# Image columns of the exponentials transposed by TensorE instead of a DMA, and rows h loaded once

## The diff under test

The seventh block gets a tile of its own (`pq`, transposed into `pti`). TensorE transposes it, through the identity, into 128 f16 columns behind the scores in the unit's own score bank, and VectorE copies it out. The DMA transposes the other six blocks. The rows h are loaded once, into one of five places (two in `hin`, three in the second expert's part of `stage`, unused until later), and stay there until the residual sum. The lists of all five engines are redone; the layernorm of a pair moves from the step before to the pair's own step.

```diff
-        hres = sb("hres", [P, 2, 2, D], F32, att)
-        pp = sb("pp", [P, NPB, 7, P], F16, att)
+        pp = sb("pp", [P, NPB, 6, P], F16, att)
+        pq = sb("pq", [P, NPB, P], F16, att)
-        pt = sb("pt", [P, NPB, 7, P], F16, att)
+        pt = sb("pt", [P, NPB, 6, P], F16, att)
+        pti = sb("pti", [P, NPB, P], F16, att)
...
+        sbanh = [b[:, :].bitcast(F16) for b in sps] + ptp
+        IC = 2 * 3 * SEQ
...
+        def h_in(p):
+            i = p % 5
+            if i < 2:
+                return hin[:, i, :, :]
+            c = 3 * FF + (i - 2) * 2 * D
+            return stage[:, 1, c:c + 2 * D].rearrange("p (j n) -> p j n", j=2)
...
             def scores(off, d):
...
                 wait(pe, "exd", 8 * p + 2 * d - 2)
+                if isb(p):
+                    wait(pe, "pie", 8 * (p - 2) + 2 * d - 2)
...
+            def turn_i(off, u):
+                p = s - off
+                if not live(p) or not isb(p):
+                    return
+                wait(pe, "pli", 8 * (p - 2) + u + 1)
+                wait(pe, "pie", 8 * (p - 2) + u + 1 - 4)
+                pe.transpose(sbanh[u % 4][:, IC:IC + P], pq[:, u % NPB, :], ident[:, :]).then_inc(S["pit"], 1)
...
             def pv(off, u):
...
                 if isb(p):
+                    wait(pe, "pie", 8 * (p - 2) + u + 1)
                     for w in range(2):
-                        pe.matmul(ops[:, z:z + 195].rearrange("p (r d) -> p r d", r=3), pt[:, u % NPB, 6, :],
+                        pe.matmul(ops[:, z:z + 195].rearrange("p (r d) -> p r d", r=3), pti[:, u % NPB, :],
                                   vi[:, j, :, w, g, :], start=w == 0, stop=False)
...
+            def evac_i(off, u):
+                p = s - off
+                if not live(p) or not isb(p):
+                    return
+                wait(v, "pit", 8 * (p - 2) + u + 1)
+                wait(v, "pvd", 8 * p + u + 1 - NPB)
+                v.tensor_copy(pti[:, u % NPB, :], sbanh[u % 4][:, IC:IC + P]).then_inc(S["pie"], 1)
...
             def cast_i(off, u):
...
-                wait(a, f"ptt{u // 2 % 2}", 16 * (turns(p, u) - 1))
+                wait(a, "pit", 8 * (p - 2) + u + 1 - NPB)
...
             def load_h(off):
...
-                wait(sp, "xna", 2 * (p - 1))
+                wait(sp, "h1d", p - 4)
                 wait(sp, "hin_ld", 16 * p)
-                sp.dma_start(hin[:, q, :, :], h_of(p)).then_inc(S["hin_ld"], 16)
-
-            def load_res(off):
...
-                sp.dma_start(hres[:, q, :, :], h_of(p)).then_inc(S["hres_ld"], 16)
+                sp.dma_start(h_in(p), h_of(p)).then_inc(S["hin_ld"], 16)
...
             def turn_p(off, v):
...
                 wait(sp, "pll", 8 * p + 2 * v + 2)
-                if isb(p):
-                    wait(sp, "pli", 8 * (p - 2) + 2 * v + 2)
                 wait(sp, "pvd", 8 * p + 2 * v + 2 - NPB)
                 sp.dma_start(pt[:, z:z + 2, :, :].rearrange("p u n c -> p (u n) c"), pp[:, z:z + 2, :, :].rearrange("p u n c -> p (u n c)"),
                              transpose=True).then_inc(S[f"ptt{v % 2}"], 16)
```

More of the change, by code:

```diff
@@ L522, in build @@
         p32 = sb("p32", [P, 2, 3, SEQ], F32, att)
-        pp = sb("pp", [P, NPB, 7, P], F16, att)
+        pp = sb("pp", [P, NPB, 6, P], F16, att)
+        pq = sb("pq", [P, NPB, P], F16, att)
         ph, pl = pp[:, :, 0:3, :], pp[:, :, 3:6, :]
-        pi = pp[:, :, 6, 0:6 * IT].rearrange("p n (r t c) -> p n t r c", r=3, t=2)
-        pt = sb("pt", [P, NPB, 7, P], F16, att)
+        pi = pq[:, :, 0:6 * IT].rearrange("p n (r t c) -> p n t r c", r=3, t=2)
+        pt = sb("pt", [P, NPB, 6, P], F16, att)
+        pti = sb("pti", [P, NPB, P], F16, att)
         ri = sb("ri", [P, 6], F32, att)
@@ L575, in build @@
         selt = sb("selt", [P, 4, NE, 8], F32, att)
-        names = """hin_ld hres_ld stat rst xna xnh x16r xtp xte pjd pjh pjl sd mxd exd phd phi pli pll ptt0 ptt1 pvd
+        names = """hin_ld stat rst xna xnh x16r xtp xte pjd pjh pjl sd mxd exd phd phi pli pll ptt0 ptt1 pit pie pvd
             rid ond ash asl att0 att1 wod h1d st2 l2r l2n l2h l2l x2p x2e rtd dld erd mhd cud cpd sld sldi dspi dsp outd vil0 vil1 vst
@@ L834, in step_pe @@
             if s < TAIL:
+                turn_i(2, 6)
+                scores(1, 0)
+                pv(2, 2)
+                item(1, 6)
+                turn_i(2, 7)
                 pv(2, 3)
@@ L838, in step_pe @@
                 item(1, 8)
+                merge(3, 0)
                 merge(3, 1)
                 pv(2, 4)
-                item(1, 9)
                 transpose_x(0)
                 pv(2, 5)
+                turn_i(1, 0)
+                turn_i(1, 1)
+                item(1, 9)
+                item(0, 0)
                 scores(1, 2)
-                item(0, 0)
-                item(0, 1)
                 pv(2, 6)
                 pv(2, 7)
+                item(0, 1)
+                turn_i(1, 2)
@@ L849, in step_pe @@
+                turn_i(1, 3)
+                count(4)
                 item(0, 2)
-                count(4)
                 scores(1, 3)
+                pv(1, 0)
+                transpose_r(3)
                 item(0, 3)
+                pv(1, 1)
                 item(0, 4)
-                transpose_r(3)
-                pv(1, 0)
-                pv(1, 1)
+                router(3)
+                turn_i(1, 4)
+                turn_i(1, 5)
                 item(0, 5)
-                router(3)
@@ L859, in step_pe @@
[L859 to L862, removed]
-            else:
[L864 to L869, removed]
+            else:
+                scores(1, 0); turn_i(2, 6); merge(3, 0); pv(2, 2); pv(2, 3); item(1, 6); turn_i(2, 7); item(1, 7)
+                scores(1, 1); pv(2, 4); pv(2, 5); turn_i(1, 0); item(1, 8); merge(3, 1); item(1, 9); turn_i(1, 1)
+                transpose_x(0); pv(2, 6); scores(1, 2); turn_i(1, 2); pv(2, 7); item(0, 0); turn_i(1, 3); count(4)
+                item(0, 1); scores(1, 3); item(0, 2); transpose_r(3); pv(1, 0); item(0, 3); pv(1, 1); router(3)
+                item(0, 4); item(0, 5); turn_i(1, 4); turn_i(1, 5); pv(1, 2); pv(1, 3); scores(0, 0); merge(2, 0)
+                turn_i(1, 6); turn_i(1, 7); merge(2, 1); scores(0, 1); pv(1, 4); pv(1, 5); turn_i(0, 0); item(0, 6)
+                turn_i(0, 1); item(0, 7); turn_i(0, 2); scores(0, 2); pv(1, 6); turn_i(0, 3); pv(1, 7); count(3)
+                scores(0, 3); transpose_r(2); pv(0, 0); pv(0, 1); turn_i(0, 4); router(2); item(0, 8); pv(0, 2)
+                turn_i(0, 5); pv(0, 3); merge(1, 0); merge(1, 1); item(0, 9); turn_i(0, 6); turn_i(0, 7); count(2)
@@ L933, in stats @@
                 for j in range(2):
-                    ch.done(v.bn_stats(bst[:, j, :], hin[:, q, j, :]), "bst")
+                    ch.done(v.bn_stats(bst[:, j, :], h_in(p)[:, j, :]), "bst")
             def aggr(off):
@@ L959, in norm_x @@
                 for j in range(2):
-                    v.tensor_scalar(xn[:, j, :], hin[:, q, j, :], mv[:, j, 0:1], rstd[:, j:j + 1], ALU.subtract, ALU.mult).then_inc(S["xna"], 1)
+                    v.tensor_scalar(xn[:, j, :], h_in(p)[:, j, :], mv[:, j, 0:1], rstd[:, j:j + 1], ALU.subtract, ALU.mult).then_inc(S["xna"], 1)
             def residual(off):
@@ L966, in residual @@
                 wait(v, "wod", 2 * p + 2)
-                wait(v, "hres_ld", 16 * (p + 1))
+                wait(v, "hin_ld", 16 * (p + 1))
                 wait(v, "outd", stored(p))
-                v.scalar_tensor_tensor(h1[:, :, :], po[:, 0:2 * D].rearrange("p (j n) -> p j n", j=2), 1.0 / WS, hres[:, q, :, :],
+                v.scalar_tensor_tensor(h1[:, :, :], po[:, 0:2 * D].rearrange("p (j n) -> p j n", j=2), 1.0 / WS, h_in(p),
                                        ALU.mult, ALU.add).then_inc(S["h1d"], 1)
@@ L1235, in step_dve @@
             if s < TAIL:
-                top_at(4)
[L1237 to L1240, removed]
+                place_img(6, 4)
+                norm(2, 0)
+                next_ids(5)
+                low(1, 4)
+                norm_x(0)
+                evac_i(2, 6)
+                low(1, 5)
+                rowmax(1, 0)
+                shift(4)
+                evac_i(2, 7)
+                low(1, 6)
+                place_img(6, 5)
@@ L1241, in step_dve @@
+                place_img(5, 2)
+                rowmax(1, 1)
+                keep_k(1)
+                total(4)
+                place_img(6, 6)
+                inv(2, 1)
+                top_at(4)
+                norm(2, 1)
+                inv_total(4)
+                low(1, 7)
+                rowmax(1, 2)
+                stats(-1)
                 chosen(4)
-                keep_k(1)
-                low(1, 7)
+                low(1, 8)
                 one_hot(4)
-                inv(2, 1)
@@ L1246, in step_dve @@
[L1246 to L1250, removed]
+                rowmax(1, 3)
+                residual(3)
+                shares(4)
+                stats2(3)
```

(220 more changed lines are left out.)

20 lines of the change are left out of this document (removed).

## What the kernel has to compute

```python
h = patch_embed(x)                       # (32, 16, 192)
h = concat([h, txt], axis=1)             # (32, 144, 192)
xn = layernorm(h)
Q, K, V = xn @ W_Q, xn @ W_K, xn @ W_V   # 12 heads of 64
p = softmax((Q @ K.T + causal_mask) / 8)
h = h + (p @ V) @ W_O
x2 = layernorm(h)
cw = top2_weights(softmax(x2 @ Wr), capacity=864)
h = h + sum_e cw[e] * (gelu(x2 @ w1[e] + b1[e]) @ w2[e] + b2[e])
```

## The kernel as it stood

| | |
|---|---|
| time, median of 3 runs | 773.08 us (771.11 to 773.2) |
| the profiled execution | 770.93 us, span 768.9 us |
| TensorE busy | 644.1 us, 84% of the span |
| VectorE busy | 555.7 us, 72% |
| ScalarE busy | 551.6 us, 72% |
| GpSimd busy | 504.3 us, 66% |
| granted TensorE clock, mean | 0.937 |

### Its profile

One profiled execution on the slowest core, in us unless ns is written; L12 is line 12 of the kernel. 1 busy time (PEld: TensorE's weight loads), 2 busy tenths in 40 slices (PEclk: granted clock), 3 DMA queues, 4 the chain that ended last, 5 costly groups with the idle time before them and its releaser, 6 DMA issues. The chain is left out here.

```text
span 768.9 us, 21760 instructions
## 1 busy us (share of the span) xinstructions
PE 644.1 (84%) x7947; PEld 522.4 (68%) x7947; DVE 555.7 (72%) x1612; ACT 551.6 (72%) x1347; POOL 504.3 (66%) x612
## 2 busy tenths in 40 slices
PE   2599297799999999998999989765419999999994
PEld 2599264588888788877788778654306777776774
DVE  6885356578999999997999979885445665555651
ACT  0977156699999888887899879763237777676770
POOL 7846513477778888988889887877541454454455
PEclk9799789899999999999999999997559999999998
DMA  8964539999989999998999888976126577766333
GB/s 287 235 171 94 166 66 156 148 162 174 157 160 166 164 174 163 180 169 154 166 159 188 173 151 150 172 125 121 45 55 154 122 160 156 155 117 107 57 35 36
DMA packets 286970, 110.55 MB, mean 144 GB/s; under 512 B 242350, under 2 KB 282011, under 8 KB 286608
## 3 DMA queue, kind: packets, MB, share of 16 engines
q1 hardware_dynamic: 275600, 98.42, 68.1%
q0 software_dynamic: 11264, 10.74, 8.4%
HBM read 34.29 MB, written 24.15 MB: 76 GB/s over the span
## 5 line engine op out<-in xcount | busy, mean ns | idle before, releaser
L1873 POOL DMA_INDIRECT out<-y,tok x56 | 89.3, 1594 | 106.2 <-DVE y L1846 105.3
L1531 POOL TENSOR_TENSOR pp<-p,pp 128x384 f16<-128x384 f32 x144 | 129.7, 915 | 29.5 <-ACT pp L1381 27.1
L1854 DVE TENSOR_TENSOR h<-g,h 128x432 f16<-128x432 f32 x96 | 58.4, 608 | 84.8 <-ACT h L1815 84.4
L692 PE MATMUL pj<-xt,wqkvh 128*128 128x256 f16 x648 | 110.3, 281 | 6.8 <-DVE qk L912 5.3
L912 DVE SCALAR_TENSOR_TENSOR qk<-pj,qk 128x512 f16<-128x512 f32 x108 | 73.6, 682 | 23.0 <-ACT qk L1346 23.0
L1580 POOL DMA_INDIRECT xg_d<-rows,sli x64 | 65.2, 1018 | 34.3 <-DVE sli L1196 19.4
L692 PE MATMUL pj<-xt,wqkvl 128*128 128x256 f16 x432 | 85.1, 280 | 0.0
L1381 ACT ACTIVATE pp<-p 128x384 f16<-128x384 f32 x144 | 73.9, 540 | 10.0 <-DMA pt<-pp 9.8
L1363 ACT ACTIVATE p<-sps,nm 128x144 f32<-128x144 f32 (+1 forms) x216 | 66.8, 397 | 17.6 <-POOL pp L1531 17.3
L1346 ACT ACTIVATE qk<-pj 128x512 f16<-128x512 f32 x108 | 68.2, 631 | 15.3 <-PE pj L692 14.6
L1363 ACT ACTIVATE p<-ptp,nm 128x144 f32<-128x144 f32 (+1 forms) x216 | 68.1, 423 | 12.8 <-DVE nm L883 11.6
(11 more groups left out here) (245 smaller groups left out, 2094.2 us busy)
## 6 DMA issues: line engine op xcount, KB each, us to landing
stage<-in_L_ffn_w SPq DMA_DIRECT2D x16, 384.0 KB, 5.8
xg_d<-zbuf SPq DMA_DIRECT2D x8, 588.0 KB, 6.6
stage<-in_L_ffn_w SPq DMA_DIRECT2D x8, 576.0 KB, 5.0
vi<-vimg_d SPq DMA_DIRECT2D x96, 32.5 KB
stage<-in_L_ffn_w SPq DMA_DIRECT2D x16, 192.0 KB, 5.7
hin<-in_txt SPq DMA_DIRECT2D x16, 192.0 KB
hres<-in_txt SPq DMA_DIRECT2D x16, 192.0 KB, 4.2
out<-h SPq DMA_DIRECT2D x16, 192.0 KB
```

Source lines behind the costliest of these rows:

```text
L692: mm = pe.matmul(bank[:, t * 256:(t + 1) * 256], (wqkvh, wqkvl)[w][:, b, c:c + P], xt[:, q, e, :], start=i == 0, stop=i == 4)
L1531: g.tensor_tensor(pl[:, u % NPB, :, :], p32[:, u % 2, :, IT:SEQ], ph[:, u % NPB, :, :], ALU.subtract).then_inc(S["pll"], 1)
L1854: v.tensor_tensor(h16[:, par, 1, m, c], g32[:, q % 2, :], h16[:, par, 0, m, c], ALU.subtract).then_inc(S["hld"], 1)
L1873: g.indirect_dma_start(out, bass.IndirectOffsetOnAxis(ap=tok[0:n, 1 - par, u, :], axis=0), y2[0:n, 1 - par, u, :], None, compute_op=ALU.ad ...
```

## Forecast, written ahead of the run

The prediction saw little slack on any engine in the attention pairs; a full VectorE would need 23.6 us a pair, 0.4 more, about 6 us over sixteen text pairs: 773 + 6 = 779 us, range 757 to 796.

## Timing with the edit

Change in run time: +4.5%.

The kernel after took 807.41 us (median of 4 runs, 805.13 to 809.49), before 772.63 us in the same comparison: a ratio of 1.0447, 95% interval 1.0419 to 1.0475. It is slower by 34.8 us, and outside the range of the forecast.

A forecast was written before the change was run, and what follows sets the result against it.

The forecast's parts named there:

- Direction: slower, since VectorE has the least room: Attention pairs: VectorE, idle 2.0 us a pair, would need 23.6 us once full; chance of slower 0.50, faster 0.38.
- The DMA does not set the pace: Attention pairs: removing one of seven transposed blocks and the second 192 KB read of h was doubted to set the pace.
- Eight copies at 0.30 us, 2.4 us a pair on VectorE, hence 0.4 us a pair too much: Attention pairs: eight 128x128 copies from a score bank exceed VectorE's 2.0 us idle; about 6 us over sixteen text pairs.
- VectorE's old busy time, 21.2 us a pair, stays as it is, and only the copies are added: Attention pairs: VectorE's 21.2 us busy of 23.2 was kept, the copies' 2.4 us added, giving 23.6 us a pair.
- A score bank comes free later: Attention score banks: free only after ScalarE, GpSimd, TensorE and VectorE pass the image columns, not after the exponentials; no size given.
- The new orders can hide some of it: Engine lists of the attention stage: new orders can hide part of the score banks' later release; no size given.

## Looking back

### Why the prediction was wrong

The main cause of the slower time (807.41 us against 772.63): the new lists start a small VectorE instruction just behind the start of a gapless run of four GpSimd subtractions, and VectorE is held until the run ends. The instruction is the router's `dl<-mx`, a subtraction of 16 numbers a row. It took 0.16 us before and 3.27 us in the settled steps after. With this one piece moved to another place and everything else of the change kept, the kernel took 788.03 us. A third buffer for the routed rows, which takes away waits for late scatters, brought it to 782.24 us. Moving two further pieces that were held for 2.9 and 2.0 us brought it to 776.12 us. Each of these was compared with fresh runs of the kernel before, and the surplus over it fell from 4.5% to 2.3%, 1.25% and 0.63% (0.36% to 0.91%). So roughly half of the loss came from `dl`, a quarter from the late scatters and a seventh from the two pieces, in this order of edits; another order could share it out otherwise, since the waits for scatters were only 3.5 us while `dl` was still held. The remaining 0.63% was not taken apart by a run. The trace of the last of these kernels shows holds that are left: in one long step a piece of the second layernorm (`xn<-h`) is held behind another run of GpSimd and ScalarE waits 4.3 us for it.

Point by point:

- *Direction: slower, since VectorE has the least room.* The direction held, and VectorE is where the time went, but not for the forecast's reason. That the direction came out right was luck.
- *The DMA does not set the pace.* Held. Loading h once, alone, took 770.24 us, a ratio of 0.9993 (0.9973 to 1.0013) to before. In the kernel after, the DMA share of the steady attention stretch fell from 0.93 to 0.72 while the time rose.
- *Eight copies at 0.30 us, 2.4 us a pair on VectorE, hence 0.4 us a pair too much.* This term was oversized: the copies take 0.20 to 0.21 us, 1.6 us a pair. Added to the old busy time of VectorE, 21.2 us a pair, they make 22.8, which would still have fitted into the old pair of 23.2.
- *VectorE's old busy time, 21.2 us a pair, stays as it is, and only the copies are added.* This is the step that failed. The busy time holds waits: an instruction held by GpSimd is recorded as one long instruction. The kernel before already had such rows. Its `ve<-mv`, 2 numbers a row, has a mean of 989 ns over eleven pairs, and in the execution below it ends 0.03 us after GpSimd's subtraction `a`:

```profile
L994 DVE TENSOR_SCALAR ve<-mv 128x2 f32<-128x2 f32 x11 | 10.9, 989 | 0.0
294.94 1.29 DVE L994 TENSOR_SCALAR ve<-mv 128x2 f32<-128x2 f32 x1
295.30 0.90 POOL L1540 TENSOR_TENSOR a<-a 128x384 f16<-128x384 f32 x1
```

  So the length of this work depends on the order of two lists, and the change rewrote both. A pair grew by 3.7 us (23.2 to 26.9), and `dl` by 3.1. The traces allow an estimate of all holds: of the VectorE instructions whose shortest execution takes under 1 us, add up by how much each execution over 0.3 us longer exceeds it. That gives 53.9 us before and 81.6 after, 27.7 us more, where the forecast allowed for none. With `dl` moved it is 57.8 us, near the old value, while the kernel is still 2.3% slower. So the amount held is not the whole account; the waits for late scatters are one part of what is left there, and the rest stays open.
- *A score bank comes free later.* True as a dependency, and it is how the hold reached TensorE: the copies that free the bank stand behind `dl`, and the scores waited up to 2.2 us for them. The path alone was not the cause in these lists: with the image columns put back on the DMA, the kernel took 808.29 us with `dl` still held, and 793.79 us with `dl` moved, against 788.03 us with the columns on TensorE. In the old lists, with the new pieces put in by hand, the kernel took 815.19 us, although `dl` was not held there and all holds, by the same estimate, add up to 33.5 us; VectorE waited for TensorE's transposes and TensorE for VectorE's copies. The forecast gave this dependency no price. How much of the 815.19 us is the path itself and how much the places chosen was not separated.
- *The new orders can hide some of it.* They did the opposite. Even with `dl` and the two other pieces moved and the third buffer, they gained nothing overall: three steps in a row took 22.9, 22.5 and 22.5 us, where the kernel before took 21.6, 23.1 and 23.0 around the same time, but the next long step took 28.3 us instead of 25.4 (from one start of ScalarE's copy into `xt` to the next).

The Trainium skill, page "SBUF — State Buffer", section "SBUF: two separate sides", has a mechanism that fits: VectorE and GpSimd share one pair of SBUF ports as an exclusive lock, and the loser blocks fully. By the same section of the Trainium skill a VectorE instruction needs the pair when it runs in a 2-port mode, or when it has two SBUF inputs while a GpSimd instruction reads SBUF. The trace agrees on which instructions are held: `dl` and the two pieces moved after it (`posa`, `sla`) have two inputs, both in SBUF, while with `dl` moved a copy from PSUM in the middle of the same GpSimd run took its usual 0.22 us. `ve` and `xn` read one SBUF tensor and were held as well; whether they ran in such a mode is in no row. The port itself is in no row either; the rows show only who is held and until when. The trace differs in the length: the Trainium skill's section speaks of one whole instruction, and here `dl` was held over four of them, 3.25 us.

### What to carry to other kernels

Before adding a VectorE instruction's time to its busy share, look for small instructions with long records, and compare the list of the neighbour: a subtraction of 16 numbers a row that takes 3.3 us here and 0.16 us elsewhere is mostly a wait, not work. When the order of VectorE or GpSimd changes, read the mean time of every small group again, and put SBUF-only VectorE pieces where GpSimd issues DMAs or waits, not behind the first of several ready subtractions. A dependency that looks costly in the diff can be free in lists made for it, and the same code costly in others (815.19 us here), so try the lists and the path apart.

### What the runs showed of the hardware

- VectorE was held over a whole gapless run of GpSimd, not over one instruction: `dl` took 3.25 us and ended 0.04 us after the fourth subtraction. The profile counts this hold as busy time of VectorE.
- A standstill of TensorE cost twice here: after 2.2 us of waiting the granted clock was 0.50 for 3.2 us, and 18 products of the scores took 1.26 us instead of 0.74. With `dl` and the two other pieces moved and the third buffer, the granted clock between 226.9 and 450 us was 0.99, against 0.95 in the kernel after.
